# Gated convolution and routed experts: ScalarE's sums for two groups, nine low halves on GpSimd, first block's rows by TensorE

## What was changed

Rows of x in the last two of four groups: ScalarE sums them, and then the squares of their distances from the mean, in place of VectorE's statistics. The low halves of pieces 3 and 7 are made by GpSimd, with a scaling on ScalarE ahead of each. The first block's rows are no longer awaited from DRAM for its normalisation: VectorE makes a table of ones and zeros (`first`), and eight float32 products on TensorE pick the rows from SBUF into a PSUM bank; the gather of that block still runs, after others, for the final addition. Filler products on TensorE around the routing are left out (three become two, five become none), and some positions in the lists change.

```diff
--- before.py
+++ after.py
@@ -47,8 +47,8 @@
     PIECES = 3 * E
     AHEAD = H * L // PIECE
     assert KF * L == PIECE and H * L == AHEAD * PIECE
-    POOL_SPLITS = (0, 4, 1, 5, 8, 2, 6)
-    DVE_SPLITS = (3, 7, 9, 10, 12, 13, 11, 14, 15, 16, 18, 17, 19, 21, 22, 20, 23)
+    POOL_SPLITS = (0, 4, 1, 5, 8, 2, 6, 3, 7)
+    DVE_SPLITS = (9, 10, 12, 13, 11, 14, 15, 16, 18, 17, 19, 21, 22, 20, 23)
     assert sorted(POOL_SPLITS + DVE_SPLITS) == list(range(PIECES))
     SPLITS = POOL_SPLITS + DVE_SPLITS
     FIRST = 5
@@ -99,7 +99,8 @@
 
         toep = store_w[:, 0:AHEAD, :].rearrange("p q n -> p (q n)").rearrange("p (h l) -> p h l", h=H)
 
-        ring = sb("ring", [P, TR * LB * NP + TR * LB * D * DB])
+        RING = TR * LB * NP + TR * LB * D * DB
+        ring = sb("ring", [P, RING])
         kv = ring[:, 0:TR * LB * NP].rearrange("p (t a n) -> p t a n", t=TR, a=LB)
         prod = ring[:, TR * LB * NP:].rearrange("p (t i a n o) -> p t i a n o", t=TR, a=LB, o=2, n=DB)
 
@@ -119,6 +120,8 @@
         mv = sb("mv", [P, B, 2])
         std = sb("std", [P, 2, B])
         rstd = sb("rstd", [P, B])
+        sums = sb("sums", [P, 2, 4])
+        minus = sb("minus", [P, 4])
         shift = sb("shift", [P, B])
 
         k_thr = sb("k_thr", [P, NBLK + 1])
@@ -145,6 +148,7 @@
         blk_of = sb("blk_of", [P, B])
         at_row = sb("at_row", [P, B, P], f16)
         at_blk = sb("at_blk", [P, B, 2, NBLK], f16)
+        unread = at_row[:, :, :].rearrange("p (i s) r -> p i (s r)", s=L // P)
         miss = sb("miss", [P, NBLK])
         fetch = sb("fetch", [P, NBLK], i32)
         store = sb("store", [P, NBLK], i32)
@@ -165,6 +169,7 @@
 
             return buf.rearrange("p t n -> p (t n)").bitcast(f16).rearrange("p (t a n) -> p t a n", t=2, a=2)
 
+        first = ring[:, RING - B * P:RING].rearrange("p (b r) -> p b r", b=B)
         xn, sg, hid, yo = ff(L), ff(F), ff(F), ff(L)
         xT, hT = both(ff(L), L), both(ff(F), F)
 
@@ -188,7 +193,7 @@
         colsum_done = sem("colsum_done"); wrc_made = sem("wrc_made")
         tanh_made = sem("tanh_made")
         ln_step = sem("ln_step"); std_made = sem("std_made"); qn_made = sem("qn_made")
-        shift_made = sem("shift_made")
+        shift_made = sem("shift_made"); summed = sem("summed"); minus_made = sem("minus_made"); squared = sem("squared")
         k_turned = sem("k_turned"); kT_first = sem("kT_first"); kT_second = sem("kT_second"); kT_made = sem("kT_made")
         q_turned = sem("q_turned"); qT_first = sem("qT_first"); qT_second = sem("qT_second"); qT_made = sem("qT_made")
         kv_made = [sem(f"kv_made{i}") for i in range(TR)]
@@ -199,7 +204,7 @@
         x2T_made = sem("x2T_made"); x2T_last = sem("x2T_last"); logits_done = sem("logits_done")
         z_made = sem("z_made"); enz_made = sem("enz_made"); route_step = sem("route_step")
         top_made = sem("top_made"); onehot_made = sem("onehot_made")
-        ranks_done = sem("ranks_done"); spots_made = sem("spots_made"); slots_done = sem("slots_done")
+        ranks_done = sem("ranks_done"); spots_made = sem("spots_made"); first_picked = sem("first_picked"); first_made = sem("first_made"); slots_done = sem("slots_done")
         slots_made = sem("slots_made"); experts_made = sem("experts_made")
         rows_made = sem("rows_made"); rows_out = sem("rows_out")
         xb_in = [sem(f"xb_in{i}") for i in range(2)]
@@ -377,12 +382,17 @@
             split_low(8)
             split_low(2)
             split_low(6)
+            split_low(3)
+            split_low(7)
 
             def gather(s):
 
-                if s >= 2:
-                    pool.wait_ge(xb_in[s % 2], 16 * (s // 2))
-                pool.indirect_dma_start(out=xb[:, s, :], out_offset=None, in_=rows_dram,
+                earlier = {0: 1, 2: 0}.get(s, s // 2)
+                if earlier:
+                    pool.wait_ge(xb_in[s % 2], 16 * earlier)
+                if s == NBLK - FULL:
+                    pool.wait_ge(first_made, 1)
+                pool.indirect_dma_start(out=xb[:, (s + FULL) % NBLK, :], out_offset=None, in_=rows_dram,
                                         in_offset=bass.IndirectOffsetOnAxis(ap=fetch[:, s:s + 1], axis=0)
                                         ).then_inc(xb_in[s % 2], 16)
 
@@ -398,7 +408,7 @@
 
             pool.wait_ge(slots_made, 1)
             pool.wait_ge(rows_out, 16)
-            for s in range(4):
+            for s in (1, 2, 3, 0):
                 gather(s)
             pool.wait_ge(slots_made, 3)
             pool.wait_ge(experts_made, 1)
@@ -450,6 +460,19 @@
                     nc.scalar.activation(in_time_blocks(qn[:, i, :], True), in_time_blocks(xrow[:, i, 0:L]),
                                          ACT.Identity, scale=rstd[:, i:i + 1],
                                          bias=shift[:, i:i + 1]).then_inc(qn_made, 1)
+
+            def measure_x():
+
+                for i in range(4, BLOCKS):
+                    act.wait_ge(x_in[i // 2], 32)
+                    nc.scalar.activation(unread[:, i - 4, :], xrow[:, i, 0:L], ACT.Copy,
+                                         accum_out=sums[:, 0, i - 4:i - 3]).then_inc(summed, 1)
+                act.wait_ge(summed, 4)
+                nc.scalar.activation(minus[:, :], sums[:, 0, :], ACT.Copy, scale=-1.0 / L).then_inc(minus_made, 1)
+                act.wait_ge(minus_made, 1)
+                for i in range(4, BLOCKS):
+                    nc.scalar.activation(unread[:, i - 4, :], xrow[:, i, 0:L], ACT.Square, bias=minus[:, i - 4:i - 3],
+                                         accum_out=sums[:, 1, i - 4:i - 3]).then_inc(squared, 1)
 
             act.wait_ge(kpad_full, 2)
             act.wait_ge(kpad_zero, 1)
@@ -469,6 +492,7 @@
             act.dma_start(gates[:, 0:1], g_xattn.partition_broadcast(P)).then_inc(gates_in, 16)
             act.dma_start(gates[:, 1:2], g_ffn.partition_broadcast(P)).then_inc(gates_in, 16)
             normalise_x(1)
+            measure_x()
             copy_k(2)
             copy_k(3)
             copy_q(1)
@@ -525,17 +549,21 @@
             high(8)
             copy_x2T(1)
             high(2)
+            scale(3)
+            scale(7)
             high(6)
             copy_x2T(2)
+            high(3)
             copy_x2T(3)
             root(3)
             act.wait_ge(z_made, 1)
             nc.scalar.activation(enz[:, :, :], z[:, :, :], ACT.Exp, scale=-1.0).then_inc(enz_made, 1)
 
+            high(7)
             high(DVE_SPLITS[0])
-            nc.scalar.activation(spare[:, :], std[:, 0, 0:1], ACT.Silu)
             high(DVE_SPLITS[1])
             high(DVE_SPLITS[2])
+            nc.scalar.activation(spare[:, :], std[:, 0, 0:1], ACT.Silu)
 
             def copy_xT(s, par):
                 act.wait_ge(xn_turned, s + 1)
@@ -708,19 +736,21 @@
                 if h + 1 < H:
                     multiply(h + 1)
                 reduce(h)
-                if h == 0:
-                    for t in (2, 3):
-                        dve.wait_ge(x_in[t], 32)
-                        ins = row_stats(0, 2 * t, 2 * t + 2)
-                    link(ins)
-                    link(row_means(0, 4, BLOCKS))
-                    spread(0, 4, BLOCKS)
                 if h == 1:
+                    dve.wait_ge(squared, 4)
+                    nc.vector.tensor_scalar(std[:, 0, 4:BLOCKS], sums[:, 1, :], 1.0 / L, EPS,
+                                            ALU.mult, ALU.add).then_inc(ln_step, 1)
+                if h == 2:
                     inverse(0, 4, BLOCKS, 3)
-                    shift_rows(4, BLOCKS)
-                if h % TR == 1 and h > TR:
+                    nc.vector.tensor_tensor(shift[:, 4:BLOCKS], minus[:, :], rstd[:, 4:BLOCKS],
+                                            ALU.mult).then_inc(shift_made, 1)
+                if h == TR + 2:
+                    add_x(0)
+                if h == TR + 3:
+                    x2_stats(0)
+                if h % TR == 1 and h > 2 * TR:
                     add_x(h // TR - 1)
-                if h % TR == 2 and h > TR:
+                if h % TR == 2 and h > 2 * TR:
                     x2_stats(h // TR - 1)
                 if h == H - 2:
                     add_x(3)
@@ -771,6 +801,9 @@
                                          per_b(startb[:, :]), ALU.add))
             link(nc.vector.tensor_tensor(place[:, :, :], place[:, :, :], oh[:, :, :], ALU.mult))
             link(nc.vector.tensor_reduce(row_of[:, :], place[:, :, :], AX.X, ALU.add))
+            nc.vector.tensor_tensor(first[:, :, :], row_of[:, :].unsqueeze(2).to_broadcast([P, B, P]),
+                                    row_num[:, :].unsqueeze(1).to_broadcast([P, B, P]),
+                                    ALU.is_equal).then_inc(first_picked, 1)
             link(nc.vector.tensor_tensor(over[:, :, :], row_of[:, :].unsqueeze(2).to_broadcast([P, B, NBLK + 1]),
                                          k_thr[:, :].unsqueeze(1).to_broadcast([P, B, NBLK + 1]), ALU.is_ge))
```

(44 more changed lines are left out.)

## The program it belongs to

```python
def attention(k, v, q, ssm_kernel, D):                # k = v = ctx, q = layernorm(x)
    kv = einsum('bhil,bhjl->bijhl', k_, v_)
    y = irfft(rfft(kv, 2 * L) * rfft(ssm_kernel, 2 * L))[..., :L]       # causal convolution over time
    out = y + kv * D[None, None, None, :, None]
    return einsum('bijhl,bhil->bjhl', out, q_)        # as B x (H * 8) x L

def experts(x, router_w, gate_w, up_w, down_w):       # 1024 rows of 256; 8 experts, 512 wide
    route = sigmoid(x @ router_w)
    max_ind, max_prob = argmax(route, axis=1), max(route, axis=1)
    out = 0
    for e in range(8):
        h = silu(x @ gate_w[e]) * (x @ up_w[e])
        out += where((max_ind == e)[:, None], h @ down_w[e], 0.0)
    return out * max_prob

x = x + tanh(g_xattn) * attention(ctx, ctx, layernorm(x), ssm_kernel, D)
x = x + tanh(g_ffn) * experts(layernorm(x), router_w, gate_w, up_w, down_w)
```

## Where the time went without the edit

| what | value |
|---|---|
| median of 3 runs | 140.33 us (140.12 to 140.77) |
| time of the profiled execution | 140.04 us |
| span of its profile | 138.2 us |
| mean granted TensorE clock | 0.973 |
| busy: TensorE (PE) | 120.9 us, 87% |
| busy: VectorE (DVE) | 107.3 us, 78% |
| busy: ScalarE (ACT) | 68.1 us, 49% |
| busy: GpSimd (POOL) | 73.7 us, 53% |
| chain that ended last | DVE 37%, PE 35%, issue 12%, DMA 7%, POOL 4%, ACT 1% |

### One profiled run, no edit

One profiled execution on the slowest core, in us unless ns is written; L12 is line 12 of the kernel. 1 busy time (PEld: TensorE's weight loads), 2 busy tenths in 40 slices (PEclk: granted clock), 3 DMA queues, 4 the chain that ended last, 5 costly groups with the idle time before them and its releaser, 6 DMA issues.

```text
span 138.2 us, 2280 instructions
## 1 busy us (share of the span) xinstructions
PE 120.9 (87%) x628; PEld 78.5 (57%) x628; DVE 107.3 (78%) x229; ACT 68.1 (49%) x115; POOL 73.7 (53%) x80
## 2 busy tenths in 40 slices
PE   4998996969999999867989799789999999999730
PEld 5995553536655566663433645457666766676520
DVE  0485899998999999995796669999999954644510
ACT  4256339458797720417405459855786623333100
POOL 7399995785999999620007655214521122202250
PEclk9999999999999999995599999999999999999999
DMA  2789999999999930000512223202120110011110
GB/s 70 207 225 272 321 385 411 409 402 410 410 407 411 409 132 0 5 0 0 230 77 68 56 67 84 77 0 74 43 38 4 37 38 12 5 38 42 34 44 10
DMA packets 9632, 20.61 MB, mean 149 GB/s; under 512 B 1677, under 2 KB 5808, under 8 KB 9488
## 3 DMA queue, kind: packets, MB, share of 16 engines
q1 hardware_dynamic: 7488, 17.32, 34.2%
q0 software_dynamic: 1056, 2.51, 6.6%
q10 hardware_dynamic: 1072, 0.58, 1.7%
HBM read 18.26 MB, written 2.53 MB: 150 GB/s over the span
## 4 chain that ended last, share of the span: by engine, by line
DVE 37%; PE 35%; issue 12%; DMA 7%; POOL 4%; ACT 1%; DVEq 1%; ACTq 0%; POOLq 0%
PE banks L1103 19%; DVE att L686 8%; DVE ring L670 5%; DVE store_w L824 4%; DVE ring L676 4%; POOL out_dram L394 4%; DMA store_w<-kpad_dram 3%; PE banks L980 3%; DVE stats L611 3%; PE banks L982 3%; PE banks L981 3%; DVE ring L673 2%; DMA skip<-in_L_xattn_D_dram 2%; PE banks L1129 2%; DMA kpad_dram<-kpad 2%
## 5 line engine op out<-in xcount | busy, mean ns | idle before, releaser
L1103 PE MATMUL banks<-store_w,ring 128*128 x264 | 46.9, 326 | 2.0 <-DVE ring L835 0.8
L357 POOL TENSOR_TENSOR ring<-kT 128x440 f32<-128x440 f32 x32 | 33.8, 1098 | 5.0 <-PE banks L982 2.7
L1103 PEld LDWEIGHTS banks<-store_w,ring 128*128 128x128 f16 x264 | 25.6, 98 | 17.2 <-issue 3.5
L497 ACT ACTIVATE store_w<-store_w 128x1024 f16<-128x1024 f32 x24 | 25.0, 1052 | 17.4 <-POOL store_w L364 10.1
L394 POOL DMA_INDIRECT out_dram<-ring,store x11 | 10.9, 995 | 33.0 <-DVE ring L851 33.0
L385 POOL DMA_INDIRECT xcs<-rows_dram,fetch x11 | 11.8, 1071 | 19.1 <-DVE miss L799 12.7
L824 DVE SCALAR_TENSOR_TENSOR store_w<-store_w 128x1024 f16<-128x1024 f32 x17 | 20.6, 1219 | 1.2 <-ACT store_w L497 1.2
L686 DVE TENSOR_REDUCE att<-ring 128x128 f32<-128x1024 f32 x16 | 19.4, 1213 | 0.0
L364 POOL TENSOR_TENSOR store_w<-store_w 128x1024 f16<-128x1024 f32 x7 | 15.0, 2172 | 2.7 <-ACT store_w L497 2.7
L980 PE MATMUL banks<-ring,store_w 128*128 128x416 f32 x32 | 14.4, 530 | 2.3 <-DVE ring L676 1.8
L981 PE MATMUL banks<-ring,store_w 128*128 128x416 f32 x32 | 13.8, 512 | 0.0
(11 more groups left out here) (117 smaller groups left out, 153.1 us busy)
## 6 DMA issues: line engine op xcount, KB each, us to landing
store_w<-in_L_ffn_gate_w_dram SPq DMA_DIRECT2D x8, 512.0 KB, 14.2
store_w<-in_L_ffn_up_w_dram SPq DMA_DIRECT2D x8, 512.0 KB, 14.6
store_w<-in_L_ffn_down_w_dram SPq DMA_DIRECT2D x8, 512.0 KB, 14.9
store_w<-kpad_dram SPq DMA_DIRECT2D x3, 512.0 KB, 6.2
rows_dram<-xcs SPq DMA_DIRECT2D x1, 1036.0 KB, 3.9
xcs<-in_ctx_dram SPq DMA_DIRECT2D x8, 128.0 KB, 3.3
xcs<-in_x_dram SPq DMA_DIRECT2D x8, 128.0 KB, 3.6
store_w<-kpad_dram ACTq DMA_DIRECT2D x2, 256.0 KB, 4.9
```

The lines of the kernel that those rows point to most:

```text
L357: nc.gpsimd.tensor_tensor(kv[:, u, a].rearrange("p (r n) -> p r n", r=APART), strided(k, 0, [(0, APART), (1, FIRSTS * B)]), strided(k, 0, ...
L497: nc.scalar.activation(part(q, 0), whole(q), ACT.Copy, scale=1.0 if q in POOL_SPLITS else WSCALE).then_inc(high_made, 1)
L1103: mm = nc.tensor.matmul(out, x_parts[:, x_low, k * P:k * P + P], w.rearrange("p o n -> p (o n)"), start=first, stop=(k == chunks - 1 and x ...
```

## Timing with the edit

Slower: a run takes 1.6% more time than it did.

| | before | after |
|---|---|---|
| median | 140.48 us (140.12 to 140.77, 4 runs) | 142.52 us (141.77 to 143.47, 4 runs) |
| ratio | 1 | 1.0157 (95%: 1.0116 to 1.0198) |
| profiled execution, its span | 140.04, 138.2 us | 143.47, 141.7 us |
| mean granted TensorE clock | 0.973 | 0.945 |

The change made the kernel about 2 us slower. The profiled execution after is the longest of its four, so its single delays are read from the trace and the whole is judged by the ratio. All ratios here compare with the kernel before on the same chip and leave out slow executions, those more than 1.5% above the quickest of their kernel.

A forecast was written before the change was run, and what follows sets the result against it. VectorE was taken as nearly always busy in attention and as the bound in the expert stretch until 91.39 us, then TensorE. A 2.9 us lead shrinks to about 1.9: 140.33 - 1.9 = 138.4 us, range 136.4 to 140.4.

The forecast's parts named there:

- GpSimd's added work beside the routing: Routing stretch: low halves moved to GpSimd; the prediction listed no time for them there, only a VectorE table and TensorE passes.
- one more table on VectorE: Routing stretch: VectorE makes one more 128x1024 table, costing 1.2 us.
- the passes that pick the rows on TensorE: Routing stretch: sixteen passes of 258 columns cost TensorE 3.5 us; five eighths of them run beside the other tables.
- The step on the attention stretch: Attention: VectorE loses about 2.6 us by the chain; ScalarE's fixed order limits the gain, transposes move about 0.9 us only.
- The rival that was named: Routing: clock stays low during picking, passes take 7 us, first block gains nothing, 141.5 us; chance of slower 0.14.
- The first block: End of routing: starts without two splits and a 1.06 us ScalarE copy ahead; normalised at about 73.5 instead of 76.45 us.
- The expert stretch: VectorE bound until 91.39 us: eight splits instead of six, 2.3 us more, waits absorb about 1.3; lead 2.9 to 1.9 us.

## Afterwards

### Why the prediction was wrong

**The forecast.** It was 138.4 us, 1.9 us faster; the kernel took 142.52 us against 140.48, a ratio of 1.0157 (1.0116 to 1.0198).

**The main cause.** GpSimd now makes the low half of piece 7 while VectorE routes. VectorE's one-hot table of 128x64 elements, 0.23 us before, stood for 1.94 us, until 0.08 us behind the end of GpSimd's 2.12 us operation. TensorE waited 2.00 us for it. With that GpSimd operation replaced by an earlier fill, and all else as changed (one low half of 24 pieces is then left out), the kernel took 140.05 us, a ratio of 0.9973 (0.9933 to 1.0012). With a GpSimd operation of the same size added to the kernel before, and no other work, it took 142.11 us beside 141.08 us of the kernel before on that chip, a ratio of 1.0129 (1.0080 to 1.0178).

**The step that failed first: GpSimd's added work beside the routing was put at nothing.** The forecast made the routing stretch longer by one more table on VectorE (1.2 us) and by the passes that pick the rows on TensorE. For the two low halves that move to GpSimd it had no term there, and gave no reason, so VectorE's routing operations kept their old lengths. Before, GpSimd had been idle from 59.63 to 72.29 us, over nearly all of them, and that kept them short: with one GpSimd operation put there one of them took 1.77 instead of 0.23 us. The Trainium skill, page "SBUF — State Buffer", section "Who interferes with whom", states that a VectorE instruction with two SBUF inputs contends with a GpSimd instruction that reads SBUF. The traces agree: beside one GpSimd operation 1.77 and 1.94 us with both inputs in SBUF, 0.22 us for a reduction with one, and VectorE's products of PSUM with SBUF stayed at 0.685 us on average.

The forecast had the first block normalised at 73.5 us; in the profiled execution it was at 78.08 us. Of these 4.6 us some 1.8 come from the attention stretch, 1.7 from the one-hot table's wait, and 1.0 from the way behind it, which took 8.01 us with the GpSimd operation away and 9.04 us with it.

**The step on the attention stretch.** The forecast took 2.6 us of statistics off VectorE and kept 0.9 us. The operation on 128x4 elements that remained took 2.42 us: it stood until GpSimd's run of products ended. The order of the query copies, of GpSimd's splits and of ScalarE's high halves was read rightly as the limit, but all of it moved 2.1 us back (GpSimd's first split from 33.18 to 35.26 us) and the last addition to x came 0.94 us later instead of 0.9 us earlier. With the standard deviation and the shifts on ScalarE the addition came at 60.19 instead of 61.87 us, and the kernel took 141.08 us, a ratio of 1.0067 (1.0016 to 1.0117). The length of this wait is luck: 0.16 us in two executions of other variants in which it began just as a product ended, and the kernel before had 0.99 us at this place.

**With both waits away** the kernel took 138.46 us, a ratio of 0.9839 (0.9703 to 0.9976), an interval that holds the forecast's 0.986 and is too wide to show more.

**The rival that was named.** The forecast's case for a slower kernel was a low clock while the rows are picked: 7 us for sixteen passes, and 141.5 us in all. The 7 us do not follow from the 0.67 us passes of 512 columns that it named, which give 5.4 us by columns; nor do its 3.5 us at the later clock from 0.454 us a pass, which give 3.7 us. The clock was low: the first ten passes took 3.28 us, the last six 1.55, 4.83 us in all. So its 141.5 us came near the measured 142.52 us by luck: the clock is a part of the loss and not the main cause. With the GpSimd operation away the ten passes took 2.45 us, and the kernel before with one GpSimd operation added took 141.31 to 141.56 us in the three executions with mean granted clocks of 0.963 to 0.975, while without it seven of eight executions with such clocks took at most 140.19 us.

TensorE's clock stayed low until 75 us, through and after its 2.00 us of idle time; with one filler product more ahead of that gap it was back before 68 us, and the ten passes took 2.45 us although the table still stood for 1.95 us. That shortened the way from the table to the places by 1.1 us; how much of the whole time it is worth, the run left open (ratio 1.0031, 0.9954 to 1.0108). Nor does the low clock need this wait: with both waits away one execution took 140.22 us at a mean granted clock of 0.946, its ten passes 3.49 us, against 137.78 to 138.46 us at 0.970 to 0.974. What decides it in such an execution stays open.

**The first block.** That it needs no splits ahead of it and no gather was right: from the end of the one-hot table to its normalisation 10.06 us passed before, 9.04 us after, 8.01 us with the GpSimd operation away. With the gather put back in place of the picking it was 9.83 us, and the kernel took 142.08 us, a ratio of 1.0116 (0.9997 to 1.0235): taking the picking away does not bring the time back, and what it is worth that interval does not show.

**The expert stretch.** The forecast let the first block's lead shrink by 1.0 us over the eight splits. From its normalisation to the point where TensorE runs without gaps it was 15.02 us before and 16.69 us after, so it shrank by 1.67 us: a term mis-sized by 0.7 us. The two more splits behind the first block are there (2.4 us), but only some 0.8 us of them went into waits, where the forecast had 1.3 us. Part of the rest is a wait of 0.43 us for the third block's gather, which the forecast did not have. From there to the end the two are alike, as forecast (46.8 and 46.9 us).

### What to carry to other kernels

Before work is moved into an engine's idle time, look at which operations of other engines run short just because it is idle: for GpSimd these are VectorE's operations with two inputs in SBUF, and here also a single-input scaling of 128x4 elements. In a profile such a wait hides as a long operation, so compare the time of small operations with that of their like: 1.94 us for 128x64 elements is not work. A chain of many 0.2 us operations is a bad neighbour for 2 us operations on GpSimd; in this kernel VectorE's operations that read PSUM (0.685 us) and its reductions (1.21 us for 128x1024) ran at their length beside GpSimd, so such a stretch is the better place.

### What the hardware showed

VectorE's waiting operation, the scaling of 128x4 elements in the attention stretch, was not always let in at the first end of a GpSimd operation. GpSimd's products took 1.05 us each (14.64 us for fourteen), back to back; the operation on 128x4 elements began at 20.21 us, two products ended at about 20.5 and 21.6 us, and it ended only with the run, at 22.63 us. With the low half of piece 7 replaced by a fill it was 2.51 us again. In the kernel before it began at 19.56 us and ended at 20.55 us, just behind the first end (0.99 us), and it took 0.16 us where it began just as a product ended. The Trainium skill, page "SBUF — State Buffer", section "Who interferes with whom", says of a VectorE instruction in a mode that uses both ports, which a scaling (`tensor_scalar`) can enter, that whichever of it and a GpSimd instruction issues first gets the shared pair of ports for the whole instruction and the other blocks. In two executions here it stood through the end of the first GpSimd product and of the second as well. So beside a back-to-back run on GpSimd such a wait can last until the run ends; the runs do not show what decides it.
